# A scan with attention work between its steps: three bursts of exps instead of five, and a written table of steps

## The chip, the cores and the metric

The kernel runs on one Trainium2 chip, on 8 cores at once. Every core runs the same program on its own data: core 2i + j takes batch element i and every second token, from token j. There is no traffic between cores. The metric is the device time of the slowest core in microseconds, as a median over several executions. Beside the times there is one profiled execution, from which all rows below are taken, on its slowest core.

## The reference

Four attention layers follow one another on x, 4 x 512 x 128 in fp32, with a context of 154 tokens per batch element. The part that decides this kernel is the first layer's state scan, which has 512 steps, each of which needs the one before:

```python
x = residual + _mha(x, base_n, W_qkv, b_qkv, W_o, b_o)        # L0: 8 heads over the context
xn = _layernorm(x, g2, beta2)
U = (xn @ W_in.T + b_in) @ Bmat                                # 64 inputs per token
def step(s, u_t):
    s = jax.nn.silu(s @ A.T) + u_t
    return (s, s)
_, states = jax.lax.scan(step, zeros, U)                       # token after token
x = residual + states @ Cmat + (mean of program_probs) @ W_prog.T + b_prog
```

L1 is a cross attention with 16 heads of 8 over the same context, with a layer norm behind it. L2 is a causal self attention over the tokens (called L2S here), a cross attention over the context (L2X), and an MLP with gelu of hidden size 512. L3 is a cross attention with 16 heads of 64 and a causal mask. All of them are softmax attentions, so each needs a maximum over its keys and exps.

## The kernel before

**Tiling.** The 512 tokens are four blocks of 128. L0, the scan and L1 run for all four blocks on every core, since a block needs the state of those before it. From L2 on, a core keeps only its own 256 tokens, two tiles of 128. Tile 0 needs blocks 0 and 1, tile 1 needs all four.

**Order.** `make_plan()` writes a list of steps; `build()` walks that list once for each engine and emits the instructions that the engine has in each step, in the plan's order, with semaphores between the engines. So the plan is the order of every engine's queue. A step that has nothing for TensorE (or ScalarE) does not stand in that engine's queue at all.

**Three stretches.** The prelude does L0 for block 0 and the scan's inputs for it. Then the scan runs: each step `scan` is one small fp32 matmul on TensorE (state and input, line 1163, recorded at the helper's line 882) and one silu on ScalarE (line 1267), which writes the next column of the states. Between two scan steps the plan puts items of all the other work that is ready: L0 for blocks 1 to 3, L1 for blocks 0 to 2, L2S and L2X for tile 0, and the keys and values of L3. Behind each step stand warm matmuls on constant data, 512 and 128 columns wide, or one of 256 where the step has other work on TensorE. After the scan comes the tail: L1 for block 3, L2S and L2X for tile 1, the MLP and L3 for both tiles. There `main` is the chain for tile 1, and `beside` holds tile 0's items, which the table TAIL deals out behind certain items of `main`, with warm matmuls in between.

**The attention of one block.** `maxima` are score matmuls into bank 0 or 1 (`max`), each reduced by VectorE (line 1476); then `negmax` cuts the negated maxima in three bf16 parts, and `negmaxT` transposes them in two halves into extra rows of the queries. Then come the units: a `score` of the keys against the queries, an exp on ScalarE into a `probs` buffer (line 1246), and `attend`, the product with the values. A context has a unit "left" for its last 26 keys and one full unit per 4 heads; tile 0 of L2S has 8 full units, which are masked. `attended_out` copies the sum, `weigh` transposes it and divides, `attendedT` turns it back, and `back` projects it and adds the residual.

**Bursts.** Silu and Exp lie in different tables of ScalarE, so in the scan the exps are gathered: `burst` puts all scores of one or two blocks into one scan step. Five of them: L0 for blocks 1 to 3 (9 units), L1 block 0 (5), L1 block 1 (5), L2S tile 0 (8), and L1 block 2 with L2X tile 0, called JOINED (10).

**Queries and keys.** Projected queries and keys are cut in three bf16 parts and laid out by feature in the partitions. `split` does it through DRAM: SP stores the parts and loads them back in their places. `stack` does it on TensorE with 24 selection matmuls against the tile `PLACE`; it is used in the tail only, and `PLACE` lies in the space of L0's queries and is loaded in the middle of the scan.

**Which item goes where.** The main list is a list of items and pauses (None), one per scan step; a second list (`aside_work`) takes the steps that are left, and the loop at the end of the scan's part decides between the two.

## Time and profile before

| what | us |
|---|---|
| median of 3 runs | 501.83 (501.40 to 501.94) |
| the profiled execution's own time | 502.05 |
| its span on the slowest core | 499.9 |
| spans of the 8 cores | 496.6 to 499.9 |
| first silu to last silu of the scan | 45.6 to 362.9 |

The span runs from the first to the last instruction of the profiled core; the execution's own time has some 2 us around it. In the profile a matmul's end is modelled, so a busy TensorE can still have room, above all here, where a large part of its work is warm matmuls that compute nothing. What ends last must be read from the chain of silus in the scan, and from the chain of one block's work before and after it.

### The profile page before, as it was taken

To read this page: it belongs to the slowest core of one execution; us is meant where nothing else is said; L and a number is where in the kernel's file an instruction comes from. 1 tells how busy PE (TensorE), PEld (TensorE's weight loads), DVE (VectorE), ACT (ScalarE), POOL (GpSimd) and SP (SyncE) were. 2 spreads that over 40 slices of the span, in tenths; PEclk is the share of its full clock that TensorE was granted. 3 is DMA by queue.
4 is the path that set the end of the run, shared out by engine and by line. 5 is a ranking of instruction groups with operands and counts; after the bars stand their busy time and mean duration, and the time that the engine had idled before them with its cause. 6 is when DMAs were issued, how large, how long until landed. Compare 5 with 4: busy or idle time off the path is not lost.

```text
span 499.9 us, 9581 instructions; the slowest of 8 cores (496.6 to 499.9 us)
## 1 busy us (share of the span) xinstructions
PE 452.6 (91%) x3780; PEld 253.3 (51%) x3780; DVE 193.1 (39%) x575; ACT 156.5 (31%) x629; POOL 28.2 (6%) x60
## 2 busy tenths in 40 slices
PE   0388999999999999999999999999978889889996
PEld 0143455554445554445545554456545534447885
DVE  2545244432241620242513144512464783443632
ACT  1012325422335233335222623372333015123220
POOL 2207300000000000000000000000000000000000
PEclk9998999999999999999999999999999999979999
DMA  4493300300100020100020002000000100000000
GB/s 116 88 247 127 96 1 1 71 12 0 33 1 1 17 63 1 34 1 1 16 49 1 2 17 49 0 2 1 17 17 2 31 1 1 1 2 1 0 7 7
DMA packets 24388, 14.23 MB, mean 28 GB/s; under 512 B 20786, under 2 KB 23346, under 8 KB 24082
## 3 DMA queue, kind: packets, MB, share of 16 engines
q1 hardware_dynamic: 24056, 12.89, 10.0%
q10 hardware_dynamic: 288, 0.73, 0.5%
q8 instruction: 31, 0.51, 0.4%
q14 instruction: 13, 0.11, 0.1%
HBM read 10.19 MB, written 3.42 MB: 27 GB/s over the span
## 4 chain that ended last, share of the span: by engine, by line
PE 81%; DVE 8%; issue 5%; ACT 4%; DMA 1%; POOL 1%; DVEq 0%; POOLq 0%; ACTq 0%
PE bank L882 78%; DVE negmax L1476 2%; ACT L1267 1%; DMA context<-in_context 1%; ACT probs L1246 1%; POOL rstd L866 1%; PE bank L1117 1%; PE bank L914 1%; DVE stats L1335 1%; PE bank L1132 1%; DVE normed L1349 0%; PE bank L1201 0%; ACT L1246 0%; DVE parts L1295 0%; DVE normedT L1387 0%
## 5 line engine op out<-in xcount | busy, mean ns | idle before, releaser
L882 PE MATMUL bank<-warm_columns,warm_weights 128*128 128x128 bf16 (+2 forms) x1012 | 245.6, 311 | 3.0 <-ACT probs L1246 2.2
L882 PEld LDWEIGHTS bank<-states_and_inputs,params 128*65 128x65 f32 x1022 | 100.3, 135 | 127.0 <-ACT states_and_inputs L1267 117.1
L1267 ACT ACTIVATE states_and_inputs<-bank 64x1 f32<-64x1 f32 x511 | 83.9, 164 | 199.8 <-PE bank L882 199.8
L882 PE MATMUL bank<-states_and_inputs,params 128*65 128x1 f32 x1022 | 140.5, 206 | 0.9 <-ACT states_and_inputs L1267 0.6
L882 PEld LDWEIGHTS bank<-warm_columns,warm_weights 128*128 128x128 bf16 x1012 | 90.1, 113 | 14.8 <-issue 5.5
L1476 DVE TENSOR_REDUCE negmax<-bank 128x2 f32<-128x320 f32 (+4 forms) x100 | 53.4, 549 | 67.8 <-PE bank L882 67.5
L1246 ACT ACTIVATE probs<-bank 128x512 f32<-128x512 f32 x64 | 37.1, 596 | 30.5 <-PE bank L882 29.8
L866 POOL TENSOR_TENSOR rstd<-rstd 128x1 f32<-128x1 f32 (+2 forms) x19 | 11.3, 592 | 415.9 <-DVE rstd L1340 415.9
L882 PE MATMUL bank<-L_queries,L_keys 102*128 102x128 bf16 (+4 forms) x224 | 23.8, 250 | 2.0 <-DVE L_queries L1431 1.6
L882 PE MATMUL bank<-L_keys,L_queries 96*128 96x160 bf16 (+2 forms) x96 | 24.4, 330 | 1.0 <-DVE negmax L1476 0.7
L882 PEld LDWEIGHTS bank<-L_queries,L_keys 102*128 102x128 bf16 (+4 forms) x224 | 17.8, 127 | 9.4 <-issue 2.7
L1492 DVE COPY attended<-bank 128x512 f32<-128x512 f32 (+1 forms) x10 | 5.9, 585 | 39.6 <-PE bank L882 39.6
L882 PE MATMUL bank<-consts 128*128 128x512 bf16 (+3 forms) x56 | 18.3, 326 | 0.0
L1431 DVE CAST L_queries<-bank 3x512 bf16<-3x512 f32 (+1 forms) x14 | 9.8, 697 | 16.2 <-PE bank L882 16.2
L1509 DVE RECIPROCAL reciprocals<-bank 128x16 f32<-128x16 f32 (+2 forms) x20 | 4.4, 218 | 26.7 <-PE bank L1117 13.4
L1542 DVE TENSOR_TENSOR residual<-bank,residual 128x128 f32<-128x128 f32 (+1 forms) x10 | 3.2, 318 | 29.1 <-PE bank L882 29.1
L882 PEld LDWEIGHTS bank<-L_keys,L_queries 96*128 96x128 bf16 (+1 forms) x96 | 10.9, 130 | 5.8 <-DVE negmax L1476 2.6
L1492 DVE COPY L_attended<-bank 128x512 f32<-128x512 f32 x2 | 1.4, 692 | 27.1 <-PE bank L882 27.1
L882 PE MATMUL bank<-L2S_keys,L2S_queries 96*128 96x512 bf16 x24 | 9.1, 384 | 2.3 <-issue 1.2
L882 PE MATMUL bank<-consts,negmax_parts 128*6 128x128 bf16 (+2 forms) x98 | 10.1, 232 | 0.7 <-issue 0.7
L914 PE MATMUL bank<-params,normed 128*128 128x128 f32 x12 | 3.3, 340 | 8.2 <-DVE normed L1349 8.2
L1307 DVE TENSOR_SCALAR L_keys<-bank,params 64x160 f32<-64x160 f32 x16 | 6.1, 383 | 10.3 <-PE bank L882 10.2
(170 smaller groups left out, 422.1 us busy)
## 6 DMA issues: line engine op xcount, KB each, us to landing
params<-in_params SPq DMA_DIRECT2D x1, 2125.0 KB, 16.9
parts_dram<-parts SPq DMA_DIRECT2D x10, 192.0 KB, 2.2
params<-in_params SPq DMA_DIRECT2D x1, 1670.0 KB, 11.4
L2S_keys<-parts_dram SPq DMA_DIRECT2D x8, 96.0 KB
parts_dram<-parts SPq DMA_DIRECT2D x3, 240.0 KB, 2.5
consts<-in_consts SPq DMA_DIRECT2D x1, 672.0 KB, 17.8
parts_dram<-parts SPq DMA_DIRECT2D x1, 576.0 KB, 3.2
L_queries<-parts_dram SPq DMA_DIRECT2D x1, 576.0 KB
```

The lines of the kernel that those rows point to most:

```text
L866: nc.gpsimd.tensor_tensor(RS[0:p, 1, at:at + n], RS[0:p, 0, at:at + n], RS[0:p, 2, at:at + n], ALU.pow).then_inc(rstd_ready, 1)
L882: return nc.tensor.matmul(out, lhsT, rhs, start=start, stop=stop, skip_group_check=True)
L914: ins = nc.tensor.transpose(G0[:, b * C:(b + 1) * C], rows, ident())
L1117: ins = nc.tensor.transpose(G0[:, p * 128:(p + 1) * 128], OS[side][:, p * C:(p + 1) * C], ident())
L1132: nc.tensor.transpose(G1[:, 0:C], CTK[:, side, :], ident()).then_inc(g1_full, 1)
L1246: nc.scalar.activation(out, SBK[st.u % 2][:, 0:w], ACT.Exp).then_inc(p_ready, 1)
L1267: nc.scalar.activation(ZU[0:S, t:t + 1], SCAN[0:S, t:t + 1], ACT.Silu).then_inc(silu_ready, 1)
L1307: return nc.vector.tensor_scalar(out, in_, scale, bias, ALU.mult, ALU.add)
L1335: ins = nc.vector.bn_stats(ST[0:p, at + b, :], src[0:p, first + b, :])
L1431: nc.vector.tensor_copy(*negmax_rows(st)).then_inc(g0_free if st.args[-1] else g1_free, 1)
L1476: nc.vector.tensor_reduce(NMX[:, slot, h0:h0 + n_h], MB[i][:, 0:n_h * n].rearrange("p (h n) -> p h n", h=n_h), AXX, ALU.max, negate=True). ...
L1492: nc.vector.tensor_copy(OS[side][:, 0:n], OB[i][:, 0:n]).then_inc(o_free, 1)
```

## The change

**The steps of the scan are written down.** A table STEPS gives each item of the main list, of tile 0's list and of the context's list the scan step behind which it stands. The pauses no longer count. Several items may share a step.

**Three bursts.** L0's burst stays. L1's maxima for block 0 are taken at steps 156 to 178 as now, but its scores wait for block 1: one burst of 10 units at step 300. L1's block 2 and L2S for tile 0 share the last one, 13 units, at step 435. L2X for tile 0 has only its maxima in the scan (steps 484 to 507); its scores, exps and all that follows go to the tail, as the first 16 items of `beside`. For the units that wait longer, four more full `probs` buffers are lent by L3's queries (`probs_full`).

Counted off against the lists, the table puts the second half of the transposed maxima of the last block into the burst's own step (71, 300, 435), with up to four attends behind the burst; the scan's inputs u1 and u2 for blocks 1 to 3 at 124 and 128 (113 and 115 before); the attends of L1's two blocks at 301 to 326; both blocks' keys for L2S at 346 and 360 and the queries at 367; L2S's maxima at 385 to 406; L2S's weigh, attendedT and back at 446, 448 and 450. Two items of TensorE share a step at 59, 318, 319, 360, 415 and 486.

**The prelude.** Block 0's queries of L0 take the `stack` way on TensorE. `PLACE` gets a tile of its own and is loaded at the start, fourth in SP's queue. For the same layout L0's `split` now has two loads instead of one. L0's values, blocks 1 to 3's norm and turn and the last projection become a `beside` list dealt out by a table PRELUDE, with 27 warm matmuls (24 before). GpSimd's second group of fills moves ahead by one layer norm.

**The tail.** TAIL is a new table: 51 items of `beside` (35 before) and 71 warm matmuls (92 before). The rest are assertions on the order, and a smaller scratch for DMA descriptors, which makes room for `PLACE`.

```diff
-FULLS, LEFTS = 8, 3
+FULLS, LEFTS, LENT = 8, 3, 4
...
+STEPS = {
+    "main": [34, 36, 38, 41, 44, 46, 47, 50, 52, 57, 57, 59, 59, 62, 65, 65, 68, 71, 71, 71, 71, 71, 71, 75, 78, 79,
...
+    "context": [198, 206, 215, 220, 224, 233, 238, 241, 242],
+    "tile": [385, 388, 391, 394, 398, 401, 403, 406, 407, 413, 415, 435, 435, 435, 439, 440, 441, 442, 443, 446, 448,
+        450, 450, 455, 456, 458, 467, 484, 486, 489, 491, 493, 495, 498, 500, 501, 504, 507],
+}
...
 TAIL = {
+    1: (2, 0), 3: (0, 1), 4: (1, 0), 5: (1, 0), 6: (2, 0), 7: (5, 0), 8: (2, 0), 9: (2, 0), 13: (0, 1), 14: (1, 1),
+    15: (1, 0), 16: (1, 4), 17: (1, 0), 19: (2, 0), 20: (0, 1), 24: (2, 2), 29: (2, 0), 37: (1, 0), 40: (0, 3),
...
+PRELUDE = {
+    0: (0, 1), 4: (0, 2), 6: (0, 1), 7: (0, 1), 13: (1, 1), 14: (1, 0), 15: (2, 3), 18: (0, 1), 19: (0, 1),
+    21: (0, 1), 23: (0, 5), 28: (1, 0), 37: (1, 1), 38: (0, 2), 39: (0, 2), 41: (0, 2), 43: (0, 1), 45: (0, 1),
+    47: (1, 1), 49: (1, 0)}
...
-        return layer in (L2S, L2X) and b == 0
+        return b == 0 and layer in (L1, L2S)
...
+    def merge(main, beside, table):
+
+        for k, item in enumerate(main):
+            n_beside, n_warm = table.get(k, (0, 0))
+            emit([item] + beside[:n_beside] + [warm] * n_warm)
+            beside = beside[n_beside:]
+        assert not beside
...
-         key_prep(L0) + [turn(L0, "x", 0, 1), project(L0, "q", "x", 0, 1, "act")] + norm("x", 1, rest) +
-         [turn(L0, "x", 1, rest)] + value_prep(L0) + [warm] * 4)
...
+        [turn(L0, "x", 0, 1), project(L0, "q", "x", 0, 1, "stack")] + stack(L0, 0) + [None] + run([(L0, 0)]) + [back(L0, 0, 1), None]
+    main += state_input(0, 1)
+    beside = [item for item in value_prep(L0) + norm("x", 1, rest) + [turn(L0, "x", 1, rest), later("prebias", "L0bo", "x", 0, NB, xd=1),
+              later("probs"), project(L0, "q", "x", 1, rest, "dve")] if item]
+    merge(main, beside, PRELUDE)
...
-    tile = PAUSE + slow_maxima(L2S, 0) + [burst((L2S, 0))] + products(L2S, 0) + front(L2X, 0, 1, "dve") + \
-        [later("prebias", "L2Xbo", "o", 0, 1, xd=1)] + PAUSE + slow_maxima(L2X, 0) + [JOIN] + products(L2X, 0)
-    JOINED = burst((L1, NB - 2), (L2X, 0))
+    JOINED = burst((L1, NB - 2), (L2S, 0), before=[lambda: values3(2)])
+    def to_maxima(b):
+        return second(b) + PAUSE + slow_maxima(L1, b)
+
+    chunk = [first, to_maxima(0),
+             to_maxima(1) + [burst((L1, 0), (L1, 1), before=[lambda: values3(0)], after=[lambda: values3(1)])] +
+             products(L1, 0) + products(L1, 1) + into_self(0) + into_self(1),
+             to_maxima(2) + [JOINED] + products(L1, 2) + into_self(2)]
+
+    tile = PAUSE + [None] * 3 + slow_maxima(L2S, 0) + products(L2S, 0) + front(L2X, 0, 1, "dve") + \
+        [later("prebias", "L2Xbo", "o", 0, 1, xd=1)] + PAUSE + [None] * 5 + slow_maxima(L2X, 0)
...
+        for name, items in placed.items():
+            while items and items[0][0] <= t:
+                item = items.pop(0)[1]
+                after_burst = after_burst or isinstance(item, tuple)
+                for step in item[1] if isinstance(item, tuple) else [item]:
+                    step()
...
+    def streamed(layer, b):
+
+        out, waiting = [], []
+        for unit in layer.units(b):
+            out += [score(layer, b, unit)] + (waiting.pop(0) if len(waiting) == HELD else [])
+            waiting.append(attend(layer, b, unit))
+        return out + sum(waiting, []) + attended(layer, b) + [back(layer, b, 1)]
...
+    beside = [item for item in streamed(L2X, 0) + mlp(0) + wide(0) if item]
+    merge(main, beside, TAIL)
...
-        PLACE = QS[L0].rearrange("p g n -> p (g n)")[:, 0:3 * 8 * STACK].rearrange("p (i n) -> p i n", i=3 * 8)
+        PLACE = sb("places", [128, 3 * 8, STACK], BF16)
...
+            sp.dma_start(PLACE[:, :, :], places_dram.rearrange("p (i n) -> p i n", i=3 * 8)).then_inc(places_in, 16)
...
-                    if st.ln in (2, 3):
+                    if st.ln in (1, 3):
...
-    nc = bacc.Bacc("TRN2", target_bir_lowering=False, num_devices=CORES)
+    nc = bacc.Bacc("TRN2", target_bir_lowering=False, num_devices=CORES, dynamic_dma_scratch_size=8192)
```

## Rows read from the trace of the kernel before

**Rows 1.** The page: the span, and the TensorE clock in 40 slices.
```profile
span 499.9 us, 9581 instructions; the slowest of 8 cores (496.6 to 499.9 us)
...
PEclk9998999999999999999999999999999999979999
```

**Rows 2.** The silus of the scan, grouped: count, ns, first and last start.
```profile
L1267 ACT ACTIVATE states_and_inputs<-bank x511: 164/164/167, 45.6 to 362.9; 64x1 f32<-64x1 f32 x171
```

**Rows 3.** ScalarE's timeline around the five bursts: start, length (us), instruction, idle before it.
```profile
83.23 0.16 ACT L1267 ACTIVATE states_and_inputs<-bank 64x1 f32<-64x1 f32 x1 [0.37 <-PE bank L882]
83.41 1.28 ACT L1246 ACT_TABLE_LOAD   x1
84.71 0.39 ACT L1246 ACTIVATE probs_left<-bank 128x256 f32<-128x256 f32 x1
...
90.92 0.16 ACT L1267 ACTIVATE states_and_inputs<-bank 64x1 f32<-64x1 f32 x1
...
149.64 0.16 ACT L1267 ACTIVATE states_and_inputs<-bank 64x1 f32<-64x1 f32 x1 [0.37 <-PE bank L882]
...
152.15 2.23 ACT L1246 ACTIVATE probs<-bank 128x512 f32<-128x512 f32 x4
155.69 0.16 ACT L1267 ACTIVATE states_and_inputs<-bank 64x1 f32<-64x1 f32 x1
...
224.77 0.16 ACT L1267 ACTIVATE states_and_inputs<-bank 64x1 f32<-64x1 f32 x1 [0.37 <-PE bank L882]
...
230.52 0.16 ACT L1267 ACTIVATE states_and_inputs<-bank 64x1 f32<-64x1 f32 x1
...
278.05 0.16 ACT L1267 ACTIVATE states_and_inputs<-bank 64x1 f32<-64x1 f32 x1 [0.37 <-PE bank L882]
...
286.18 0.17 ACT L1267 ACTIVATE states_and_inputs<-bank 64x1 f32<-64x1 f32 x1
...
328.19 0.16 ACT L1267 ACTIVATE states_and_inputs<-bank 64x1 f32<-64x1 f32 x1 [0.37 <-PE bank L882]
...
336.51 0.16 ACT L1267 ACTIVATE states_and_inputs<-bank 64x1 f32<-64x1 f32 x1
```

**Rows 4.** ScalarE's timeline: after one full attend, and after a late back.
```profile
158.49 0.16 ACT L1267 ACTIVATE states_and_inputs<-bank 64x1 f32<-64x1 f32 x1 [0.52 <-PE bank L882]
...
296.21 0.16 ACT L1267 ACTIVATE states_and_inputs<-bank 64x1 f32<-64x1 f32 x1 [1.02 <-PE bank L882]
```

**Rows 5.** VectorE's timeline: u2's copy into the scan's inputs.
```profile
117.18 0.56 DVE L1551 COPY states_and_inputs<-bank 64x384 f32<-64x384 f32 x1 [0.95 <-PE bank L882]
```

**Rows 6.** The prelude's timeline: ScalarE, VectorE and SP's queue.
```profile
15.91 0.37 ACT L1215 ACTIVATE projected<-bank,scaled_bias 128x128 f32<-128x128 f32 x1 [2.74 <-PE bank L882]
...
17.61 0.67 DVE L1335 BATCH_NORM_STATS2 stats<-residual 128x6 f32<-128x128 f32 x3
...
19.81 0.86 DVE L1349 TENSOR_SCALAR normed<-residual,mean_var,rstd 128x128 f32<-128x128 f32 x3 [0.98 <-POOL rstd L866]
...
20.55 0.70 SPq L780 DMA_DIRECT2D L_queries<-parts_dram  x1
...
26.31 1.69 DVE L1476 TENSOR_REDUCE negmax<-bank 128x3 f32<-128x480 f32 x3 [1.40 <-PE bank L882]
```

**Rows 7.** DMA issues: the load of the places, KB and us to landing.
```profile
L_queries<-in_places SPq DMA_DIRECT2D x1, 576.0 KB, 5.5
```

**Rows 8.** The tail's timeline: the stack of L1's block 3, and what follows its attends.
```profile
365.57 0.35 DVE L1307 TENSOR_SCALAR projected<-bank,scaled_bias 128x128 f32<-128x128 f32 x1 [0.58 <-PE bank L882]
...
367.20 1.51 PE L882 MATMUL bank<-parts,L_queries 128*96 128x128 bf16 x24 [1.24 <-issue]
...
368.77 0.30 PE L882 MATMUL bank<-L_keys,L_queries 96*128 96x320 bf16 x1
...
381.55 0.69 DVE L1492 COPY attended<-bank 128x512 f32<-128x512 f32 x1 [1.41 <-PE bank L882]
...
383.63 0.33 PE L1132 MATMUL bank<-params,attended_tok 128*128 128x128 f32 x1 [0.68 <-DVE attended_tok L1510]
```

More of the change, by code:

```diff
@@ L175, in make_plan, with hold, release @@
     o_last = [0, 0, 0]
-    full_used, left_used = [0] * FULLS, [0] * LEFTS
-    scanning = [False]
+    full_used, left_used = [0] * FULLS + [None] * LENT, [0] * LEFTS
+    scanning, now, sent = [False], [0], {}
     order, turned_for = {}, {}
+    held = {}
+    def hold(what, owner):
+        assert held.setdefault(what, owner) == owner, (what, owner)
+    def release(what, owner):
+        assert held.pop(what) == owner
     def add(kind, *args, **events):
+        assert not ("g0" in held and events.get("g0"))
         plan.append(Step(kind, args, count))
@@ L234, in split @@
         add("split", layer, what, first, n, loads[slot], sp=1)
-        loads[slot] += 3 if what == "k" and not layer.own_keys and layer.per_tile == 2 else layer.per_tile
+        sent.update(((what, layer.name, b), now[0] if scanning[0] else 16) for b in range(first, first + n))
+        loads[slot] += 3 if what == "k" and not layer.own_keys and layer.per_tile == 2 else 2
         for b in range(first, first + n) if what == "q" or layer.own_keys else [0]:
@@ L371, in step @@
                 add("attended" if layer.wide else "attended_out", layer, b, p, i, count["a"], aside(layer, b), o=1)
+                release(("attended", i), (layer, b))
+                if not layer.wide:
+                    hold(("heads first", aside(layer, b)), (layer, b))
                 o_last[i] = count["o"]
@@ L481, in make_plan @@
         [x for b in range(1, NB) for x in products(L0, b)[:-2]] + [back(L0, 1, rest), None] + state_input(1, rest)
-    wide_values = [dict(before=[lambda: values3(0)], after=[lambda: values3(1)]), dict(before=[lambda: values3(2)])]
-    chunk = [first] + [second(b) + PAUSE + slow_maxima(L1, b) + [burst((L1, b), **wide_values[b]) if b < NB - 2 else JOIN] +
-                       products(L1, b) + into_self(b) for b in range(NB - 1)]
-    tile = PAUSE + slow_maxima(L2S, 0) + [burst((L2S, 0))] + products(L2S, 0) + front(L2X, 0, 1, "dve") + \
-        [later("prebias", "L2Xbo", "o", 0, 1, xd=1)] + PAUSE + slow_maxima(L2X, 0) + [JOIN] + products(L2X, 0)
@@ L491, in make_plan @@
+    streams = {"main": sum(chunk, []), "tile": tile, "context": context_work}
+    placed = {name: [(t, item) for t, item in zip(STEPS[name], [x for x in items if x])] for name, items in streams.items()}
     scanning[0] = True
-    main, after_burst = [], False
-    aside_work = [(198 + 5 * i, item) for i, item in enumerate(context_work)]
+    full_used[FULLS:] = [0] * LENT
+    after_burst = False
     for t in range(1, T):
-        if t % C == 0 or t == 1:
-            main = main + chunk[t // C]
-        if t == 2 * C:
-            add("places")
+        now[0] = t
@@ L520, in make_plan @@
-        if t // C >= PER_BATCH and not main and tile:
-            aside_work, tile = aside_work + [(0, x) for x in tile], []
-        for step in item[1] if isinstance(item, tuple) else [item]:
-            if step:
-                step()
+        scan, n_plan, after_burst = plan[-1], len(plan), False
+        for name, items in placed.items():
[4 more added lines that the diff above has]
+                    step()
```

90 lines of the change are left out of this document (43 added, 47 removed), and 22 rows, old and new, of tables (STEPS, TAIL).

## The prediction, made before the changed kernel was run

> **What bounds the kernel now.** I read the page first, for the span and the clock [rows 1], then ScalarE's timeline from end to end, because the scan is a chain of 511 steps that no engine can shorten. It divides the span in three: a prelude up to the first silu at 45.6 us, the scan up to the last one at 362.9, and a tail of 137.0 to the end [rows 2]. In the scan a plain step takes 0.53 us: a silu of 0.16 after a wait of 0.37 for the matmul (the row at 224.77 [rows 3]). 510 such steps would be 270.3 us; the scan takes 317.3, so 47.0 us are what other work puts into the chain. The reader should see in rows 3 where most of it lies: five gaps between neighbouring silus, at 83.23 to 90.92 (7.69), 149.64 to 155.69 (6.05), 224.77 to 230.52 (5.75), 278.05 to 286.18 (8.13) and 328.19 to 336.51 (8.32). Each less its own step, they sum to 35.94 - 5 x 0.53 = 33.3 us. These are the bursts: a table load of 1.28 to Exp, the exps (4 in 2.23 us, 0.56 each), and a load of 1.28 back to Silu, which ends the gap: exps done at 154.38, silu at 155.69. The other 13.7 us are small: a step with a full unit's attend is 0.16 + 0.52 = 0.68, so 0.15 over; one step waited 1.02 instead of 0.37, because three queued steps of L2S and L1 met on VectorE [rows 4]. In the prelude the first maxima are reduced at 26.31 to 28.00, although queries were projected on ScalarE at 15.91: they went to DRAM and back, and their second DMA is only issued at 20.55 [rows 6]. In the tail VectorE, TensorE and ScalarE hand each other one block's work, with warm matmuls in the holes [rows 8].
>
> **The bursts.** Before, they hold 9, 5, 5, 8 and 10 exps; afterwards 9, 10 and 13. Two go away, and the five exps of L2X go to the tail.
> The one of L0 keeps its items: 7.69 - 0.53 = 7.16. The second is the burst of L1's block 0 (5.52) with five more exps at 0.56: 8.3. The third is the burst of L1's block 1 (5.22, also with part 2 of L3's values) with the eight masked units of L2S. What these cost per unit comes from their own burst: the silu at 278.05 ends at 278.21 and a load of 1.28 follows; the gap ends at 286.18 after another 1.30; between 279.5 and 284.9 the 8 units take 5.3 to 5.4, some 0.66 each [rows 3]; TensorE, with a mask over 512 columns per unit, is slower there than the exp. 5.22 + 5.3 = 10.5. In all three bursts the second half of the transposed maxima now stands in the burst's own step, ahead of the scores: four more matmuls at 1.51/24 us [rows 8], 0.25. Sum: 7.16 + 8.3 + 10.5 + 0.75 = 26.7 against 33.3, a gain of 6.6. Bounds: 8 if the halves hide under the table load, 5.5 if each waits a whole VectorE copy (0.69 [rows 8]) more.
> The Trainium skill ("ScalarE: Activation LUTs", What ACT_TABLE_LOAD costs) puts a drain of about 1.38 us beside every load; by that, four switches fewer would give 5.5 us more. The rows disagree: the silu at 83.23 ends at 83.39, the load starts at 83.41, and the first exp stands at 84.71, 0.02 us after the load [rows 3].
>
> **The rest of the scan.** Off the chain: the four full attends of L2X, and two each of L0 and L2S that now stand behind a burst's scores and run under its last exps and the load back: 8 x 0.15 = 1.2. The second halves no longer have steps of their own: three steps at about 0.2, 0.6. The meeting at 296.21 (1.02 - 0.37 = 0.65) is gone, since its three steps stand two apart with nothing of L1's split beside them. On the chain: u2 moves from step 115 to 128, and step 129 reads what it writes, so VectorE's copy of 0.56 us [rows 5], hidden before, is waited for, with a semaphore's delay 0.6. Six steps hold two matmul items where each held one (an attend beside a back, a maximum beside a transposition): at 0.15 each that is 0.9 at most; I take half, as three of the six are light. Net -1.4, between -3.5 and +1. Steps that only VectorE, GpSimd or SP execute don't stand in the scan's order at all, so where the table puts them costs nothing unless VectorE's own order suffers; the maxima of L2S stand 18 steps after their queries' projection, as now. More buffers for probs, lent by L3's queries, and the shorter descriptor scratch take no instruction: nothing, as every DMA that the scan waits for keeps at least 16 steps (8.5 us) to land in. Scan: -8.0 (-11.5 to -4.5).
>
> **The prelude.** Block 0's queries no longer go through DRAM. In the tail the same stack takes from VectorE's projected copy at 365.57 to the first stack matmul at 367.20, 1.63 us [rows 8]. From 15.9, and with a copy of L0's values between, that puts the first half at about 18.3 on TensorE. The second half's copy comes later, because blocks 1 to 3's statistics and norms now stand ahead of it in VectorE's queue: they take 17.61 to 20.67 now, 3.06 us [rows 6]. With the left values' copies (about 0.8) the second half is copied at 22.1 to 22.8, and the three reductions (1.69) end at 24.5 instead of 28.0: -3.5. From there on the chain to the first silu is as it was, with some 0.3 less warm matmul in front of the transposed maxima: -3.8. Bounds: -5 if the norms slip behind, as the first half allows; -1.5 if the stack's table of places is late. It is a 576 KB load, now fourth in SP's queue at the start; in the middle of the scan it landed in 5.5 us [rows 7], and it has until 18.
>
> **The tail.** It gains 16 items of L2X's block 0 and loses 21 of its 92 warm matmuls. The exps stand in ScalarE's queue ahead of the first half's copy, whose input comes at about 368; 1.28 + 5 x 0.56 from 363.0 is 367.1, so they are covered. What isn't covered is the order on TensorE: two attends ahead of the second half, and then weigh and attendedT ahead of the first maximum. From the copy of what was attended to that transposition takes 381.55 to 383.63, 2.08 us, and the second half's copy (0.69) stands in between [rows 8]. The copy can start at about 369.1, so the transposition is over near 371.5, and the first maximum moves from 368.77 to there: +2.7; L2X's back waits 0.6 more behind it. +3.3 at that point. The rest of the tail has the same items with fewer warm matmuls, for which I take off 0.8. +2.5 (0 to +5).
>
> **Sum.** The profiled execution took 502.05 around its span of 499.9 [rows 1]; the median is 501.83, 0.22 less. 502.05 - 8.0 - 3.8 + 2.5 = 492.75, or 492.5 as a median.
>
> **Rivals.**
> - *The tail hides nothing of L2X.* A load of 1.28, five exps (2.8), the chain of 2.08 and a back with its wait (1.0) come to 7.2: 497.2. For it: weigh and attendedT do stand in front of the main chain. Against: scores and exps are there before the stack's parts are cut.
> - *The tail takes nothing.* The slice around 437 to 450 us has the clock at 0.7 [rows 1], up to 0.3 x 12.5 = 3.7 us of it; with other work there this may vanish, and with fewer warm matmuls the 2.5 too: 502.05 - 8.0 - 3.8 - 1.2 = 489.
> - *The places come late*, and the stack starts when the DRAM way did: prelude 0, 496.3. Against: 5.5 us from a start before 3 [rows 7].
> - *Drained switches.* ScalarE empties before each load, so that a switch costs twice its load of 1.28 [rows 3]; four switches fewer then give 5.1 more: 487.4. Against: the 0.02 us above.
> - *Slower: the clock falls in the scan.* With several items in a step and only the short warm matmul, TensorE might be granted less for a stretch. The slice at 0.7 loses at most 3.7; to eat 9.3 us, two and a half such slices are needed, some 19 us at the lower level. Then 502 and more. Against: all slices of the scan after its start stand at 9 [rows 1], and steps without items keep their 640 columns.
>
> **How the numbers follow.** The case above, 0.55, its own range 490 to 495.5; the tail hiding nothing 0.15; the tail free 0.17; late places 0.06; drained switches 0.02; the clock 0.05. About 0.2% (1 us) is what a measurement here can tell from no change. Only the last case ends above 501, and a mixture of late places and an exposed tail comes near no change: slower 0.05, same 0.03, faster 0.92. The range runs from the lower end of the free tail to just past the exposed one: 487 to 497.5.
>
> **What would show it.** Three pairs of table loads in the scan instead of five; gaps of 7.9, 9.1 and 11.3 us between silus; a wait of about 1.0 instead of 0.37 after u2 near step 128; VectorE's first three reductions over by 24.5 and the first silu at about 41.8; a scan of 309 us; the tail's first maximum 8.6 us behind the last silu instead of 5.9, and a tail of 139.5. It would be wrong if steps with two items cost a VectorE round trip instead of 0.15, or if the tail's later stages take up, or hand on, the 3.3 us of its start.

## The result, and the profile of the changed kernel

The changed kernel takes 497.68 us (median of five runs, 495.46 to 498.08) against 501.94 (five runs, 501.4 to 503.07) for the kernel before on the same chip: a ratio of 0.9906, with a 95% interval of 0.9888 to 0.9923. It is faster, by 0.94%, where 1.9% was forecast, and its time lies 0.2 us above the range of 487 to 497.5.

First the spans, one row for each core, with the mean granted clock of TensorE. The reader should look at how far the cores lie apart.

```profile
core 0: 487.0 us, clock 0.996
core 1: 486.9 us, clock 0.996
core 2: 486.1 us, clock 0.996
core 3: 488.3 us, clock 0.989
core 4: 492.6 us, clock 0.986
core 5: 488.0 us, clock 0.993
core 6: 484.3 us, clock 1.000
core 7: 496.0 us, clock 0.972
```

Before, all eight lay between 496.6 and 499.9 [rows 1]; now they lie between 484.3 and 496.0, and the time is that of the slowest. Split at the first and the last silu of the scan, as the prediction did, the slowest core and the mean of the eight read differently (us):

| | slowest: core 4 before, core 7 after | mean of eight | forecast |
|---|---|---|---|
| prelude, to the first silu | 45.62 to 47.85: +2.23 | 44.76 to 41.36: -3.40 | -3.8 |
| scan | 317.24 to 309.46: -7.78 | 317.30 to 309.90: -7.40 | -8.0 |
| tail | 137.07 to 138.66: +1.59 | 135.54 to 137.38: +1.84 | +2.5 |
| span | 499.9 to 496.0: -3.9 | 497.6 to 488.65: -8.9 | -9.3 |

The mean core did nearly what was forecast, though in the prelude not by the forecast's own steps, as a later section shows. The slowest did so in the scan and in the tail, and lost in the prelude what it should have gained.

The page of core 7, span and granted clock in 40 slices of 12.4 us [rows 1]: the third and fourth slice are at 5, which is 1.2 instead of 2.4 GHz.

```profile
span 496.0 us, 9584 instructions; the slowest of 8 cores (484.3 to 496.0 us)
...
PEclk9955999999999999999999999999999989999999
```

ScalarE on core 7, the silus as one group (count, ns, first and last start) [rows 2] and then the timeline around the three bursts [rows 3].

```profile
L1319 ACT ACTIVATE states_and_inputs<-bank x511: 164/164/166, 47.9 to 357.3; 64x1 f32<-64x1 f32 x171
```

```profile
86.48 0.16 ACT L1319 ACTIVATE states_and_inputs<-bank 64x1 f32<-64x1 f32 x1 [0.37 <-PE bank L933]
...
94.57 0.17 ACT L1319 ACTIVATE states_and_inputs<-bank 64x1 f32<-64x1 f32 x1
...
219.02 0.16 ACT L1319 ACTIVATE states_and_inputs<-bank 64x1 f32<-64x1 f32 x1 [0.37 <-PE bank L933]
...
228.29 0.16 ACT L1319 ACTIVATE states_and_inputs<-bank 64x1 f32<-64x1 f32 x1
...
304.28 0.16 ACT L1319 ACTIVATE states_and_inputs<-bank 64x1 f32<-64x1 f32 x1 [0.37 <-PE bank L933]
...
311.78 2.57 ACT L1298 ACTIVATE probs<-bank 128x512 f32<-128x512 f32 x4
314.37 1.28 ACT L1319 ACT_TABLE_LOAD   x1
315.66 0.16 ACT L1319 ACTIVATE states_and_inputs<-bank 64x1 f32<-64x1 f32 x1
```

Three gaps of 8.09, 9.27 and 11.38 us (forecast 7.9, 9.1 and 11.3); less a step each they are 27.15 instead of 33.3. The last three rows also keep the rival of drained switches down: exps end at 314.35, the load lies from 314.37 to 315.65, and the silu starts 0.01 later.

Around u2, VectorE, TensorE and ScalarE of core 7 [rows 4, 5]: the step that reads u2's columns waits for the copy.

```profile
125.72 0.86 PE L933 MATMUL bank<-L_attended,params 128*64 128x384 f32 x2
126.61 0.56 DVE L1604 COPY states_and_inputs<-bank 64x384 f32<-64x384 f32 x1 [1.96 <-PE bank L933]
127.23 0.28 PE L933 MATMUL bank<-states_and_inputs,params 128*65 128x1 f32 x2 [0.65 <-DVE states_and_inputs L1604]
...
127.55 0.16 ACT L1319 ACTIVATE states_and_inputs<-bank 64x1 f32<-64x1 f32 x1 [1.69 <-PE bank L933]
```

The wait is there, and it is 1.32 over a plain step's 0.37, not 0.6: the matmul of u2 (0.86) and the copy (0.56) stand behind each other in it.

The prelude of core 7 [rows 6], with SP's issues: this is where the reader should stay.

```profile
19.19 1.64 SPq L840 DMA_DIRECT2D L_keys<-parts_dram  x2
...
20.56 2.56 PE L933 MATMUL bank<-parts,places 128*96 128x128 bf16 x24
20.87 0.52 SPq L843 DMA_DIRECT2D params<-in_params  x1
...
25.63 0.38 PE L933 MATMUL bank<-L_keys,L_queries 96*128 96x160 bf16 x3 [2.31 <-DMA L_keys<-parts_dram]
...
26.05 1.70 DVE L1529 TENSOR_REDUCE negmax<-bank 128x3 f32<-128x480 f32 x3 [1.68 <-PE bank L933]
```

Block 0's queries are there in time: the stack's matmuls are done at 23.1, and the first half is copied by 22.67. But the first maximum doesn't start before 25.63, because L0's keys, on their way back from DRAM in two loads issued from 19.19 on, have not landed. TensorE stands still for 2.31 us. What follows is in the stretches of core 7 and, below, in two of the same of core 6 (length, busy time of each engine, the granted clock as the number behind POOL's, DMA share and GB/s).

```profile
23.00:26.00 3.00, 0.69 (x7) 0.32 (x5) 1.35 (x4) 0.00 (x0) 0.00 (x0) 1.00 0.95 328
26.00:30.00 4.00, 3.61 (x13) 1.14 (x10) 2.39 (x7) 0.00 (x0) 0.00 (x0) 0.52 1.13 318
30.00:50.00 20.00, 16.76 (x85) 9.07 (x85) 8.58 (x19) 4.80 (x11) 7.90 (x16) 0.50 0.47 142
```

```profile
26.00:30.00 4.00, 2.72 (x41) 1.84 (x41) 1.78 (x3) 1.82 (x4) 0.00 (x0) 1.00 0.93 174
30.00:50.00 20.00, 16.62 (x112) 7.59 (x112) 8.94 (x20) 5.63 (x25) 13.46 (x24) 1.00 0.44 161
```

Core 7 does this work at half clock for 23.9 us (from 26.2), core 6 at full clock. From first maximum to first silu core 7 takes 22.2 us, core 6 16.3. Four cores show a fall at 23.6 to 26.2 us (3, 4, 5 and 7, with idle times of TensorE of 1.0, 3.0, 1.0 and 2.3 us ahead of the first maximum; on core 4 the fall begins within that time, on the others behind it); cores 0, 1 and 6, which idled for under 0.9, show none there, nor does core 2 with 1.0. Before, TensorE didn't idle ahead of the maxima on any core, and the only fall in the prelude was one of 3.4 us at 40 to 42.6 on each.

But the clock wasn't up before, either. The record of the granted clock begins at 29.8 to 35.7 us on the cores of the kernel before, and at 20.2 to 22.7 after the change; ahead of its start a digit of 9 in rows 1 says nothing. The warm matmuls of 512 columns tell the level: those that follow each other start 0.43 us apart where the record stands at half and 0.22 us apart where it stands at full, and ahead of the record's start they are 0.43 apart in both kernels. On core 4 before, four of them against six later:

```profile
27.68 1.86 PE L882 MATMUL bank<-warm_columns,warm_weights 128*128 128x512 bf16 x4 [0.21 <-DVE negmax L1476]
...
37.64 1.46 PE L882 MATMUL bank<-warm_columns,warm_weights 128*128 128x512 bf16 x6
```

On core 6 after the change the same six stand at 23.95:

```profile
17.29 1.46 PE L933 MATMUL bank<-warm_columns,warm_weights 128*128 128x512 bf16 x3
...
23.95 1.46 PE L933 MATMUL bank<-warm_columns,warm_weights 128*128 128x512 bf16 x6 [0.35 <-DVE negmax L1529]
```

So the change also brings the rise to 2.4 GHz forward, by 7 to 15 us; warm matmuls and the stack's 24 keep TensorE of core 6 busy from 17.29 on, but for short holes. From the end of the first three reductions to the first silu it was 16.3 to 17.6 us before; after, it is 14.2 on cores 1 and 6, which show no fall, 15.1 on cores 0 and 2 with one of 3.4 us, 17.0 to 17.1 on cores 3, 4 and 5 with two falls each, and 20.1 on core 7.

The DMA issues (KB each, median us to landing) [rows 7]: the table of places took twice the 5.5 us that it had taken in mid-scan, and x, which VectorE's first statistics wait for, took 10.1 instead of 8.1 beside it (8.7 instead of 7.7 in the mean of the eight cores).

```profile
places<-in_places SPq DMA_DIRECT2D x1, 576.0 KB, 10.9
...
residual<-in_x SPq DMA_DIRECT2D x1, 256.0 KB, 10.1
```

The tail of core 7 [rows 8], from the last silu at 357.31:

```profile
363.68 0.69 DVE L1545 COPY attended<-bank 128x512 f32<-128x512 f32 x1 [1.99 <-PE bank L933]
...
366.14 0.30 PE L933 MATMUL bank<-L_keys,L_queries 96*128 96x320 bf16 x1
...
379.56 0.69 DVE L1545 COPY attended<-bank 128x512 f32<-128x512 f32 x1 [0.18 <-PE bank L933]
```

L2X's copy at 363.68 stands in front of the first maximum, as forecast, and that starts 8.83 us behind the last silu (5.91 before, 8.6 forecast). L1's own copy stands 22.25 behind it, 3.6 later than before (3.3 forecast). Before, four cores (0, 4, 5 and 7) showed a fall of 3.4 to 6.8 us at 439 to 442; none does there now. That is part of why the slowest core's tail rose by only 1.6 us, and those of the cores without a fall, before and after, by 2.3 to 2.7.

### The profile page after: what moved, and what is told of

The parts are those of the page before. It is cut to its first block, busy times and chain, and to the rows that moved or that the text cites. A ratio compares the mean times of both kernels' runs of the same rounds, so it can differ in the third digit from the quotient of the medians.

```text
span 496.0 us, 9584 instructions; the slowest of 8 cores (484.3 to 496.0 us)
## 1 busy us (share of the span) xinstructions
PE 455.4 (92%) x3798; PEld 252.9 (51%) x3798; DVE 193.9 (39%) x575; ACT 153.3 (31%) x626; POOL 28.1 (6%) x60
## 4 chain that ended last, share of the span: by engine, by line
PE 77%; DVE 8%; DMA 7%; issue 4%; ACT 2%; SPq 1%; POOL 1%; DVEq 0%; POOLq 0%; ACTq 0%
PE bank L933 74%; DMA residual<-in_x 2%; DMA parts_dram<-parts 2%; DVE negmax L1529 1%; PE bank L1169 1%; DMA L_keys<-parts_dram 1%; POOL rstd L917 1%; PE bank L965 1%; DMA L2S_queries<-parts_dram 1%; DMA L2S_keys<-parts_dram 1%; SPq L837 1%; ACT probs L1298 1%; PE bank L1184 1%; DVE normed L1401 1%; DVE stats L1387 1%
## 5 line engine op out<-in xcount | busy, mean ns | idle before, releaser
L933 PEld LDWEIGHTS bank<-warm_columns,warm_weights 128*128 128x128 bf16 x1006 | 88.8, 114 | 18.6 <-issue 8.2
L1298 ACT ACTIVATE probs<-bank 128x512 f32<-128x512 f32 x56 | 32.7, 596 | 30.4 <-PE bank L933 29.5
L1359 DVE TENSOR_SCALAR L_keys<-bank,params 64x160 f32<-64x160 f32 x16 | 6.1, 384 | 24.4 <-PE bank L933 24.3
L933 PEld LDWEIGHTS bank<-L_keys,L_queries 96*128 96x128 bf16 (+1 forms) x96 | 11.3, 133 | 6.2 <-DMA L_keys<-parts_dram 2.6
L933 PE MATMUL bank<-L2S_queries,L2S_keys 102*128 102x128 bf16 x96 | 9.3, 219 | 0.5 <-DVE L2S_queries L1484 0.3
L933 PE MATMUL bank<-normedT,params 128*128 128x128 f32 (+1 forms) x24 | 7.3, 392 | 2.3 <-DVE normedT L1439 2.2
## 6 DMA issues: line engine op xcount, KB each, us to landing
consts<-in_consts SPq DMA_DIRECT2D x1, 672.0 KB, 17.6
places<-in_places SPq DMA_DIRECT2D x1, 576.0 KB, 10.9
```

The lines of the kernel that those rows point to most:

```text
L933: return nc.tensor.matmul(out, lhsT, rhs, start=start, stop=stop, skip_group_check=True)
L1298: nc.scalar.activation(out, SBK[st.u % 2][:, 0:w], ACT.Exp).then_inc(p_ready, 1)
L1359: return nc.vector.tensor_scalar(out, in_, scale, bias, ALU.mult, ALU.add)
```

## Experiments

Three theories stood at the start. A: the loss is in the prelude, where TensorE waits for L0's keys and its clock falls. B: it is in the prelude too, but because the load of the places delays x. C: it lies behind the prelude, and the prelude's way is as good as forecast. All ratios are to the kernel before on the same chip, with their 95% intervals; its median was 501.4 to 502.1 us on each of the chips.

**The prelude of before in the changed kernel.** Queries of block 0 through DRAM, the parameters loaded where they were and the places right behind them; scan and tail as changed.

```diff
-        [turn(L0, "x", 0, 1), project(L0, "q", "x", 0, 1, "stack")] + stack(L0, 0) + [None] + run([(L0, 0)]) + [back(L0, 0, 1), None]
...
-    merge(main, beside, PRELUDE)
+    emit(norm("c", 0, CB) + norm("x", 0, 1) + [later("ctx_turn", g0=1), later("biases"), later("operand", L0)] +
+         key_prep(L0) + [turn(L0, "x", 0, 1), project(L0, "q", "x", 0, 1, "act")] + norm("x", 1, rest) +
+         [turn(L0, "x", 1, rest)] + value_prep(L0) + [warm] * 4)
...
-                    if st.sp == 0:
+                    if st.sp == 1:
```

> The changed kernel with the prelude of before: block 0's queries go through DRAM again, the params and the places are loaded behind them, GpSimd fills as before; scan and tail are the changed ones. Theory A (the scan and the tail went as forecast, and what failed is the prelude, where TensorE waits for L0's keys and its clock falls on some cores, so that the slowest of eight pays): the first silu is back at 43.7 to 45.6 us, the scan takes 309.5, the tail 137.2, so the slowest span is 492 and the time 494.5: faster than the changed kernel. Rival C (the loss lies behind the prelude, in the scan or the tail, and the prelude gained its 3.8): the gain of the prelude is taken away, 501.

497.25 us, 0.9894 (0.987 to 0.9918): neither A's number nor C's. First silus at 45.9 to 47.8, up to 2.2 later than before, and first maxima at 26.7 to 27.9 instead of 24.3 to 25.7. The old order was slower here than in the old kernel, so something that it shares with the changed kernel delays the keys or queries. What the two share is how L0's parts are loaded. The record of the clock begins at 32.1 to 38.5 us again, so it is the new way of the prelude that brings the rise forward.

**Parameters behind the keys.**

```diff
+                        sp.wait_ge(stacked[s], 16 * (loaded + 2))
                         sp.dma_start(par[2][:, :], params_dram[2][:, :]).then_inc(par_in[2], 16)
```

> The changed kernel, where SP issues the large loads (params 2 and 3, the rows of ones, the selection, the second constants) only when L0's keys have landed. Theory A: the keys' two loads no longer share the DMA engines with what is issued right behind them, they land some 2.5 us after their issue at 17.5 on every core, TensorE has no gap above 1 us ahead of the first maxima, the clock stays at its upper level until some 37 us, the first silu stands at 38.4 to 39.6 on all cores: 487 to 489. Rival B (the places loaded at the start delay x and the rest of the prelude, and the wait for the keys is not what costs): the first silus still spread by 3 us and more, 494 to 497.

491.56 us, 0.9786 (0.9762 to 0.9811), 6 us under the changed kernel. On core 7, the slowest:

```profile
19.03 1.66 SPq L840 DMA_DIRECT2D L_keys<-parts_dram  x2
23.41 0.34 SPq L844 DMA_DIRECT2D params<-in_params  x1
...
23.44 0.38 PE L934 MATMUL bank<-L_keys,L_queries 96*128 96x160 bf16 x3 [0.69 <-DMA L_keys<-parts_dram]
```

From issue to first maximum all cores take 4.3 to 4.5 us, where the changed kernel's take 4.5 to 6.5, and no core falls near 24 us. All spans lie between 486.4 and 488.0. A holds for the landing and for the fall. It missed the time (487 to 489), the first silus (38.4 to 41.3 instead of 38.4 to 39.6) and the idle time ahead of the first maximum, which is still up to 1.3 us, without a fall behind it.

**More warm matmuls in the wait.** `18: (0, 1)` becomes `18: (0, 9)` in the table of the prelude.

> The changed kernel with eight more warm matmuls of 512 columns (1.7 us) ahead of L0's first maxima, in the place where TensorE waits for the keys. Theory A's clock half (the gap lets the clock fall): no fall near 24 to 26 us on any core; cores that had no gap lose about 1.1 us, the slowest one wins 4 to 5: 491 to 493. Rival B: nothing to bridge, the cores lose up to 1.7 us: 497.5 to 499.

494.24 us, 0.9842 (0.9813 to 0.9871). Falls at 27 us only on the two cores that still waited (1.6 and 1.3 us). The time lies between A's forecast and B's. It gains 3.4 us though the keys land no earlier (4.5 to 6.4 us behind their first issue, by the last update of their semaphore, as in the changed kernel), so the clock is a part of the cost by itself.

**Places behind x.** `sp.wait_ge(x_in, 16)` ahead of the load of the places.

> The changed kernel, where SP issues the load of the places only when x has landed. Rival B: x lands at 8 to 9.5 us as before instead of 9.1 to 11.3, all that follows moves ahead by as much on the late cores: 492 to 494. Theory A: x moves ahead by some 1.3 us, but the keys still share the DMA engines and TensorE still waits for them, so the clock still falls on some cores: 496 to 497.

494.94 us, 0.9872 (0.9839 to 0.9904): x's statistics start at 8.5 to 9.6 us instead of 9.1 to 11.3, but falls near 24 us remain on four cores, with waits of up to 3.2 us. The time lies between the two forecasts, and the interval overlaps that of the changed kernel; B alone doesn't explain the loss.

**Both of the last two waits.**

> Both cures of the prelude in one kernel: the places are loaded only when x has landed, and the large parameter loads only when L0's keys have landed. If the prelude alone holds the missing time (A) and the late x has its own share (B), first silu 38 to 39.3 us on every core, scan 309, tail 137.3: 487.5 to 488.5 us, 3 to 4 below the run with late parameters alone (491.6). If x is not on the path once the keys are early, the time is that run's, 491 to 492.

491.6 us, 0.9796 (0.9774 to 0.9817): no gain over the late parameters alone, although all first silus stand at 38.2 to 39.4. The slowest cores now are those on which the clock fell in the scan: core 3, first silu at 39.04, took 313.1 us for the scan, and core 4, without a fall there, 309.0.

**The kernel before with L0's parts in two loads.** The prediction gave this part of the change no term.

```diff
-                    w, s, rows = width(layer, what, n), st.sp % SLOTS, STACK // layer.per_tile
+                    w, s, rows = width(layer, what, n), st.sp % SLOTS, STACK // 2
...
-                    for a in range(layer.per_tile):
-                        half = dram.rearrange("i (a d g) n -> a i d g n", a=layer.per_tile, d=layer.hd)[a]
+                    for a in range(2):
+                        half = dram.rearrange("i (a d g) n -> a i d g n", a=2, d=8)[a]
```

> The kernel before with one edit of the change alone: L0's split parts are loaded back as two DMAs of 8 partitions' halves each, not as one. The prediction gave this nothing. If a second load behind each first one delays the landing, the first maxima come 1.5 to 2 us later (26 to 27.5 instead of 24.3 to 25.7) and the time is 503 to 504; if it is free, 501.9 and first maxima where they were.

509.92 us, 1.0151 (1.0123 to 1.0179): 8 us slower by this alone, four times what was expected. It strikes twice: first maxima at 25.3 to 28.5, and in the scan a wait for the queries of blocks 1 to 3, of 1.1 to 2.6 us on the eight cores (none before). On core 0, the last update of these queries' semaphore comes at 62.55, 7.7 us behind their first issue (4.4 to 5.3 on the eight cores before). That core's maxima on TensorE behind that wait, with ScalarE's next silu and the stretch that follows:

```profile
62.64 0.37 PE L882 MATMUL bank<-L_keys,L_queries 96*128 96x160 bf16 x3 [2.06 <-issue]
...
63.11 0.16 ACT L1267 ACTIVATE states_and_inputs<-bank 64x1 f32<-64x1 f32 x1 [2.46 <-PE bank L882]
```

```profile
64.00:78.00 14.00, 14.00 (x94) 8.84 (x92) 5.75 (x15) 3.27 (x20) 0.00 (x0) 0.51 0.00 0
```

Behind the wait of 2.06 us the clock is at half for 13.7 us, and a plain step takes 0.67 instead of 0.53. This also accounts for the first experiment, whose first maxima waited 0.9 to 2.4 us for block 0's queries, loaded in the same form.

**No early warm matmuls.** Entries 0, 4, 6 and 7 of the prelude's table left out.

> The changed kernel without the warm matmuls of the prelude's first four entries (ahead of the places' work), everything else as it is. If the wait for the keys is what the clock falls after (A), the falls near 24 us stay, on three or four cores, and the time is 497 to 498. If the early warm matmuls, which start TensorE's work sooner, bring the fall forward (D), it is gone or returns to 40 us as before the change, and the time is about 493.

494.81 us, 0.9859 (0.9837 to 0.988). The falls stay (25.5 to 26.7 us on cores 0, 3, 4 and 7), as A says; the time lies between A's forecast and D's, 2 to 3 us better than A said, and why stayed open. The record of the clock begins at 18.6 to 23.3 us, so these four entries aren't what brings the rise forward.

**Both waits, u2 earlier, and warm matmuls ahead of L2S's first maximum.** `ahead_warm` puts four warm matmuls in front of the first of its items.

```diff
-        82, 85, 86, 90, 94, 95, 97, 99, 101, 105, 107, 111, 111, 116, 120, 124, 128, 128, 133, 134, 137, 139, 140,
+        82, 85, 86, 90, 94, 95, 97, 99, 101, 105, 107, 111, 111, 116, 120, 123, 126, 128, 133, 134, 137, 139, 140,
...
-    tile = PAUSE + [None] * 3 + slow_maxima(L2S, 0) + products(L2S, 0) + front(L2X, 0, 1, "dve") + \
+    tile = PAUSE + [None] * 3 + ahead_warm(slow_maxima(L2S, 0)) + products(L2S, 0) + front(L2X, 0, 1, "dve") + \
```

> Both cures of the prelude, u2's copy two steps earlier (so that it doesn't stand behind L1's work of step 128), and four warm matmuls ahead of L2S's first maximum in the scan, where TensorE waits and the clock fell on some cores. Expected: the step after u2 waits 0.65 over a plain one instead of 1.32, no fall of the clock near 267 to 276 us, and the time 0.7 to 1.5 us under the run with both cures, about 487: faster than both kernels. If the falls in the scan don't lengthen the slowest core, only the 0.7 of u2 shows.

488.41 us, 0.9731 (0.9713 to 0.9749). That is 3.2 under the run with both cures, where 0.7 to 1.5 was expected, and over the 487 that was named. No core falls in the scan, the two steps behind u1 and u2 cost 0.91 over plain ones instead of 1.63, and all spans lie between 482.8 and 486.0. The place of the fall, in the changed kernel on core 4 (3.4 us from 272.8), is a wait for L2S's queries:

```profile
272.86 0.61 PE L933 MATMUL bank<-L2S_keys,L2S_queries 96*128 96x512 bf16 x1 [1.25 <-DMA L2S_queries<-parts_dram]
...
274.05 0.17 ACT L1319 ACTIVATE states_and_inputs<-bank 64x1 f32<-64x1 f32 x1 [2.37 <-PE bank L933]
```

**One load.** The changed kernel with L0's parts loaded in one piece. The stack of block 0 needs L0's order of rows for this, so the table of places comes in two versions, one after the other.

```diff
-                    w, s, rows = width(layer, what, n), st.sp % SLOTS, STACK // 2
+                    w, s, rows = width(layer, what, n), st.sp % SLOTS, STACK // layer.per_tile
...
-                    for a in range(2):
-                        half = dram.rearrange("i (a d g) n -> a i d g n", a=2, d=8)[a]
+                    for a in range(layer.per_tile):
+                        half = dram.rearrange("i (a d g) n -> a i d g n", a=layer.per_tile, d=layer.hd)[a]
```

> The changed kernel with one part undone: L0's split parts come back as one DMA of 96 rows, as before the change, not as two of 48. (The table of places holds L0's order of rows at first, and is loaded again with the other layers' order behind the queries of blocks 1 to 3.) The large parameter loads stay right behind the keys. If the second load of the keys is what comes late (its issue alone takes 1.6 us of SP), the first maxima stand at 21 to 22.5 us on all cores, the falls of the clock near 24 us go, and the time is 491.5 to 493. If the large loads behind delay the keys whether they come in one or in two, the falls near 24 stay and the time is 496 to 498.

492.87 us, 0.9802 (0.9771 to 0.9832), with the parameters still right behind the keys. On core 1, the slowest:

```profile
18.44 0.34 SPq L840 DMA_DIRECT2D L_keys<-parts_dram  x1
18.82 0.43 SPq L843 DMA_DIRECT2D params<-in_params  x1
...
22.76 0.38 PE L938 MATMUL bank<-L_keys,L_queries 96*128 96x160 bf16 x3 [0.19 <-DMA L_keys<-parts_dram]
```

From issue to first maximum 3.7 to 4.4 us on all cores, first maxima at 20.2 to 23.5, and no fall before 35 us.

**Everything together, and seven warm matmuls in the hole ahead of the first silu.** `43: (0, 1)` becomes `43: (0, 8)`.

> Everything that helped, in one kernel: parameters behind the keys, places behind x, one load for L0's parts, u2's copy two steps earlier, four warm matmuls ahead of L2S's first maximum, and seven more in the hole of 2.2 us ahead of the first silu (where TensorE waits for VectorE's norm), behind which the clock still fell on most cores for 3.4 to 6.8 us. If that hole is what the fall follows, no core falls at 35 us, the first silu stands at 36 to 37.5 us on all, and the time is 486 to 487.5. If the fall there has nothing to do with the hole, 488.4 as without these seven.

488.06 us, 0.9722 (0.9689 to 0.9755): not told apart from 488.41, and over the 486 to 487.5 expected. Falls at 35 to 37 us are left on two cores, for 3.4 us, instead of on five; the first silus stand at 37.4 to 38.4, instead of 36.7 to 39.5.

**Two loads of unbroken halves.** As the run with one load, but products 0 to 2 and then 3 to 5, 48 rows each.

```diff
+                            half = dram.rearrange("i (d g) n -> i d g n", d=16)[3 * a:3 * (a + 1)]
```

> As the run with one load, but each of L0's split parts comes back in two loads of 48 rows again, cut so that either half is one unbroken stretch of DRAM (products 0 to 2, then 3 to 5), where the change cuts by features, so that each of its halves is six stretches. If the number of loads is what costs, first maxima and time are those of the changed kernel: 22 to 25.6 us, falls near 24, 496 to 498. If the broken form costs (its issue took 0.89 us against 0.34 for the unbroken one), two unbroken loads issue in about 0.35 each, the first maxima stand at 21 to 23.5 us, and the time is 492 to 494. The Trainium skill (DMA: Bandwidth & Descriptors, Why a DMA increments its semaphore by 16 and not by 1) has a transfer use as many of 16 engines as divide the outermost lengths of both its sides, which would be 6 for a half of six stretches and 16 for an unbroken one; by it the second outcome is the one to expect.

492.51 us, 0.9805 (0.9783 to 0.9828), as with one load. On core 3, the slowest:

```profile
18.88 0.80 SPq L843 DMA_DIRECT2D L_keys<-parts_dram  x2
19.73 0.42 SPq L846 DMA_DIRECT2D params<-in_params  x1
...
23.17 0.37 PE L941 MATMUL bank<-L_keys,L_queries 96*128 96x160 bf16 x3
```

This run and the one with one load also carry the two versions of the table of places; the kernel before with the broken halves, where no table changed, shows their cost without it. So it isn't that there are two loads. It is that each of the change's halves is six broken stretches of DRAM: same bytes, same rows, twice the issue (1.60 us against 0.76) and later landing. By the last update of the keys' semaphore, the broken halves land 4.2 to 4.5 us behind the first issue when the parameters are held back (three runs), the one unbroken load 2.6 to 2.8 (the run with everything together). What is queued behind delays either form by up to 2 us: 4.5 to 6.4 in the changed kernel, 2.8 to 4.4 with one load. The Trainium skill (DMA: Bandwidth & Descriptors, Why a DMA increments its semaphore by 16 and not by 1) says how many of 16 engines a transfer gets: the largest number up to 16 that divides the outermost lengths of both sides, so an estimate of 6 for a half of six stretches against 48 rows. The traces agree with this. Within 8 us of the keys' first issue their semaphore is updated 16 times on every core with one load, 32 times with two unbroken halves, and 14 times with the two broken ones: on core 7 of the changed kernel two updates come early, at 1.13 and 1.92 us, then six from 4.65 to 5.23 and six from 6.00 to 6.40, so six for each half.

**One load, and the warm matmuls ahead of L2S's first maximum.**

> The run with one load (492.9 us) with one addition: four warm matmuls ahead of L2S's first maximum in the scan, where TensorE waits 0.9 to 2 us for a transfer and on some cores the clock then fell for 3.4 to 6.8 us near 267 to 276 us. u2's copy stays where the change put it. If those falls set the slowest core in part of the runs, the scan is 308.5 to 310 us on all eight cores and the time 490.5 to 492; if only the prelude's spread sets it, 492.5 to 493.5.

490.56 us, 0.9769 (0.9749 to 0.9789), 2.3 under the run with one load, which was on another chip and whose interval overlaps this one. The run with unbroken halves (492.51), itself no different from one load, was on the same chip as this one: the two lie 2.0 apart, and none of their executions overlap. No core falls in the scan, which takes 309.2 to 310.1 on all of them, though the four matmuls lengthen the silu's wait behind L2S's first maximum to 0.96 over a plain step on each core.

## Why the prediction missed, step by step

**The bursts, -6.6:** right. Their share went from 33.3 to 27.15, -6.15; each gap is within 0.2 us of its forecast. The bounds don't follow from their reasons (hiding three halves of 0.25 would give 7.4, not 8, and three copies of 0.69 would leave 4.5, not 5.5), but the result lies within either pair.

**The rest of the scan, -1.4:** right as a sum on the slowest core, where 13.7 became 309.46 - 270.3 - 27.15 = 12.0, so -1.7. Within it u2's wait was underrated (1.32 for 0.6), and gains elsewhere, which no run takes apart, made up for it; that is luck. The claim that every DMA that the scan waits for has time to land is wrong: L2S's queries were late in the first maximum's step, by 0.7 us on core 7 and by 2.0 on core 4. Before, that step waited 0.7 to 1.1 us longer than a plain one on every core, and no core fell there. On the cores where the clock falls at that wait now, the scan took up to 313 us in the runs with a cured prelude. That is the rival of a falling clock in the scan, but not its mechanism: not crowded steps, but a wait for a transfer.

**The tail, +2.5:** right. Cores without a fall went from 134.5 to 134.9 us to 137.2, and the first maximum moved by 2.9 (2.7 forecast).

**The prelude, -3.8:** this is the step that failed, in both of its terms.

The first is "the three reductions (1.69) end at 24.5 instead of 28.0: -3.5". The maxima need queries and keys, and the sum followed the queries alone: VectorE's order and the stack were timed, the keys were taken as there. They had been, for lack of need: on core 4 before, the keys landed at 19.85 and the queries, whose DMA was issued behind them, at 25.58, just ahead of the first maximum at 25.71. With the first half of the queries copied at 22.67 on core 7, 3 us earlier, the keys became what comes last, and the same change made their loads slower. That edit, a line that splits L0's parts by features, was given no term at all. It costs 4.8 us in the changed kernel (497.68 against 492.87 with one load) and 8.0 in the kernel before. On six cores the reductions still end at 24.2 to 24.5, but on core 4 at 27.0 and on core 7 at 27.75; of core 7's 3.25 us too many, 2.31 are the wait for the keys, and the rest fits x, whose statistics start at 11.33 there instead of 9.38.

The second is "From there on the chain to the first silu is as it was", less 0.3. It was 17.6 us on core 4 before, on a clock at half until 35.5 us. It is 14.2 on cores whose clock has risen by 21.4 and stays up, and 20.1 on core 7, where it falls again for 23.9 us. Neither the earlier rise nor the fall had a term. 27.75 + 20.1 is core 7's first silu at 47.85, where 24.5 + 17.3 = 41.8 was forecast. And the sum was one core's chain, while the time is that of the slowest of eight. That the mean core's prelude gained 3.40 all the same is luck: 2.4 ahead of the end of the reductions, where 3.5 was forecast, and 1.0 behind it, where 0.3 was.

With this one part undone the kernel takes 492.87 or 492.51, where 492.5 was forecast. That isn't all the prediction's merit. The mean first silu with one load stands at 39.3, 5.5 us earlier than before: 2.9 from the reductions, and 2.5 from the chain behind them with the clock up. It is not the bound of -5 "if the norms slip behind": on core 6 of the changed kernel the norms, at 21.09, still stand ahead of the second half's copy at 21.98. The cores' spread, 483.3 to 489.1, takes much of it back.

**Rivals.** The late places (0.06): they took 10.9 us, not 5.5, but landed at 13.1 on core 7, ahead of the stack's first matmul at 20.56, so the stack didn't wait for them, and moving them gained nothing that the interval tells from noise. The free tail (0.17) was half right: the fall behind the slice at 0.7 is gone, and the 2.5 is there all the same (its sum of 489 takes off the one and leaves the other in; without both it would be 486.5). The exposed tail (497.2) came near the measured time by a mechanism that the profile refutes: the tail is at its forecast.

## What to carry to other kernels

When a change brings one input of a join forward, price the other inputs at the new time: the one that was early for free becomes the last. Read a changed transfer for its form as well as its bytes, and try it by itself. Before a chain is taken "as it was", see at which clock it ran, by the spacing of like matmuls where the record is silent. On several cores forecast the slowest, not a typical one: behind a wait of 2.3 us on TensorE one core's clock fell and cost it 5.9 us against another, and four warm matmuls in a wait of that kind were worth some 2 us here.

## What the runs showed of the hardware

- A load of 120 KB in six stretches took SP 0.89 us to issue (the second 0.71), one of 240 KB in one stretch 0.34, halves of 120 KB in one stretch 0.34 and 0.42. From first issue to the last update of the semaphore: 4.2 to 4.5 us with nothing large behind, 4.5 to 6.4 with a load of 1670 KB and more behind; for the unbroken load 2.6 to 2.8 and 2.8 to 4.4; for two unbroken halves with the same behind 2.7 to 4.0, on one core 5.5. The semaphore was updated 14, 16 and 32 times.
- The clock's fall behind a wait is no certainty: with one load core 3 waited 1.4 us, and with unbroken halves core 5 waited 2.4, without a fall near it, while two cores of the changed kernel fell behind 1.0. What decides between them stays open. Falls ahead of the last 20 us lasted 3.4, 6.8, 10.2, 13.7, 23.9 and 27.3 us. The record of the clock, at full, begins at 29.8 to 35.7 us in the kernel before and at 20.2 to 22.7 in the changed one; ahead of it warm matmuls of 512 columns start 0.43 us apart, behind it 0.22.
- VectorE's norm of 128x128 took 1.27 us beside GpSimd's fills (at 41.82 on core 7), and 0.35 for the same shape in the tail (376.43), before the change as after it. The prelude's last hole holds this, and it wasn't tried to move the fills.

```profile
41.82 1.27 DVE L1401 TENSOR_SCALAR normed<-residual,mean_var,rstd 128x128 f32<-128x128 f32 x1 [0.66 <-POOL rstd L917]
41.84 1.17 POOL L871 MEMSET L_keys<- 96x1280 f32 x1
...
376.43 0.35 DVE L1401 TENSOR_SCALAR normed_own<-residual_own,mean_var,rstd 128x128 f32<-128x128 f32 x1 [0.66 <-POOL rstd L917]
```
